# Two graph attention layers and a relational one on one core: the norm taken later in the step, run ends through one pair of products, keys turned once by TensorE

## The chip, the cores and the metric

The kernel runs on one core of one Trainium2 chip. The metric is the device time of one execution in microseconds (us); lower is better. Three timed runs of the kernel before gave 7017.24, 7017.44 and 7030.54 us, a median of 7017.44 us.

## What is computed

Graph of 12,500 nodes with 256 features, 212,500 edges sorted by destination. The reference, cut to what matters:

```python
h = relu(layernorm(x))                          # eps 1e-5
# two GAT convolutions (4 heads of 64), each with a self loop for the first 6,250 nodes;
# src, dst below are the edges with these loops
h = (h @ W).reshape(n, 4, 64)
a_s, a_d = sum(h * att_src, -1), sum(h * att_dst, -1)
e = leaky_relu(a_s[src] + a_d[dst], 0.2)
ex = exp(e - segment_max(e, dst)[dst])
out = segment_sum(h[src] * (ex / segment_sum(ex, dst)[dst]), dst) + b
# elu after each convolution, then
x = x + out
# relational convolution: mean over the edges of each of 8 types, a product by type
h = relu(layernorm(x))
m = segment_sum(h[src] * edge_weight, edge_type * N + dst) / max(count, 1)
x = x + einsum('rnc,rco->no', m, weight) + h @ root + bias
```

## The kernel before, in words

There are four stages, one after the other. `first_nodes` takes the norm of the nodes in 33 groups of 3 x 128 rows and multiplies by W1. Then come `gat(0)`, `gat(1)` and `relations()`, each a loop of 26 turns of 4 steps, 104 steps in all. A step is one chunk of 16 x 128 edges: GpSimd (POOL) gathers their source rows from a table in HBM with 16 indirect DMAs (L572 in the two attention stages, L577 in the last) into one of four slots. A step also belongs to a window of 128 destination nodes that starts at a known row.

In a step of `gat`, VectorE (DVE) takes running maxima of the scores along the runs of equal destination (L1154 to L1162), TensorE (PE) transposes the ends of these runs (`run_ends_over`, L866, four products of 8 columns each: two places in PSUM, each once with `ident` and once with the reversed `rident`), ScalarE (ACT) copies the cuts (`cuts`, L660), DVE scans over the 128 lists (`sequence_maxima`, L1164), ACT writes the sequence in reverse (`flipped`, L664), and PE brings both directions back (`bring_back`, L874, two products). DVE multiplies the gathered rows by their weights in three parts (L1282, tiles 0-4, 5-8, 9-12), ACT does the last three tiles (`share`, L674), and PE adds them up by one-hot products into PSUM (`add_up`, L845). The one-hot of the keys comes from DVE (`compare`, L1120), its transpose from ACT in two passes over 2048 elements (`transposed_onehot`: L634 squares key minus row into `far`, L639 takes relu of 1 minus it). PE uses the transpose for a look-up of the destination scores (`look_up`, L832). Every step also finishes the nodes of the window before it: `scores`, `combine`, `finish` on DVE and `elu` on ACT.

In `gat(1)` the window's nodes get their second norm. `finish` leaves the variance at the end of a step (L1237, L1239); ACT takes the standard deviation in two small instructions at the end of its own step (`deviation`, L711), behind the four copies of `products` (L699); DVE opens the next step with `normalise` (L1241); PE opens it with `transpose_h` (L880), ACT with `transposed_h` (L682). At the end of PE's step `products` multiplies by the eight relation matrices (L899, 16 records of 128x512) and ACT copies the results to `w_y`. In `gat(0)` nothing is normalised: `finish` gives `w_h` directly and a single `product` (L890) stands near the head of the step.

The order on each engine is written out by hand: each engine has its own program, and semaphores tie them. DVE opens a step with L1277 and the maxima of step+1, so it needs the gather of step+1 there. SP (SyncE) issues the loads and stores of a step in one fixed order (L464 to L474): records and scores of step+3 (L427, L428), the keys broadcast to all partitions (L407), own rows, then `store_window`, which in `gat(1)` waits for the transposed nodes (L450) and for the last product's copy (L454) before the next step's records are asked for.

The keys of each chunk must reach all partitions. At the start SP loads the 13,440 pieces of 64 bytes of keys (L385), then nine relation matrices (L388, L389). DVE waits for the keys (L987) before it plans the steps, and cuts them to 16 bits (L1047); after the node stage SP stores them to `short_keys` (L399), in the order list p, tile t. In this order L634 reads every sixteenth element.

## Time and profile before

| | us |
|---|---|
| median of three timed runs | 7017.44 |
| the profiled execution: its own time | 7012.42 |
| its span, first to last instruction | 7010.5 |
| node stage ends, first gather of `gat(0)` | 254.3 |
| first gather of `gat(1)` | 2425.0 |
| first gather of `relations()` | 4904.5 |

| engine | busy us | share of the span |
|---|---|---|
| PE (matmul) | 5113.0 | 73% |
| POOL | 4747.4 | 68% |
| DVE | 4443.6 | 63% |
| ACT | 3575.8 | 51% |

A share is an average over stages that are bound by different things, and POOL's gaps between two gathers (0.30 us each) are not counted as busy. The mean granted TensorE clock over the span is 0.853 of full speed.

### The profile page before, as it was taken

The page shows a single profiled execution, that of the slowest core. Times are in us where ns is not written, and L with a number is a line of the kernel's source. Part 1 is how long each engine was busy: PE and PEld are TensorE (multiplying, and loading weights), DVE is VectorE, ACT ScalarE, POOL GpSimd, SP SyncE. Part 2 cuts the span into 40 slices and gives each one's busy share as a digit, 9 for nine tenths or more (in the row PEclk, how much of TensorE's full clock was granted, in tenths as well). Part 3 has the DMA queues.
Part 4 walks back from the last instruction along what each step waited for, and adds up shares of the span by engine and source line. Part 5 has one row for each costly group of instructions (what it writes and reads, how often), then busy time and mean ns, then how long its engine had stood idle before and what let it go on. Part 6 is the DMA issues. An engine that isn't in the chain of part 4 may idle for free.

```text
span 7010.5 us, 99374 instructions
## 1 busy us (share of the span) xinstructions
PE 5113.0 (73%) x22598; PEld 3355.8 (48%) x22598; DVE 4443.6 (63%) x13323; ACT 3575.8 (51%) x6450; POOL 4747.4 (68%) x5022
## 2 busy tenths in 40 slices
PE   5577777777777578888888888887666666666666
PEld 3344445445445345555555555554444444444444
DVE  5477777777777667666676666665555455555554
ACT  2455555555555456656565666655333333333333
POOL 0477777777777476666666666662777777777776
PEclk9788888888888789999999899898777877787778
DMA  5555555555555466656666666654555555555554
GB/s 125 141 150 148 150 149 148 150 150 148 150 149 147 109 179 190 190 179 190 179 193 183 185 187 185 188 178 142 156 153 150 153 154 152 150 154 154 151 151 139
DMA packets 662639, 1117.97 MB, mean 159 GB/s; under 512 B 270036, under 2 KB 448084, under 8 KB 648916
## 3 DMA queue, kind: packets, MB, share of 16 engines
q0 software_dynamic: 239616, 668.26, 36.6%
q1 hardware_dynamic: 407748, 434.59, 19.5%
q10 hardware_dynamic: 15120, 13.77, 0.6%
q14 instruction: 146, 1.20, 0.1%
q8 instruction: 9, 0.15, 0.0%
HBM read 934.24 MB, written 181.90 MB: 159 GB/s over the span
## 4 chain that ended last, share of the span: by engine, by line
PE 26%; POOL 23%; issue 8%; DVE 5%; ACT 4%; DMA 0%; POOLq 0%; DVEq 0%; SPq 0%; ACTq 0%
POOL shared L577 22%; PE psum L848 11%; PE psum L899 10%; DVE shared L1282 2%; ACT far L634 1%; ACT w_y L699 1%; PE psum L841 1%; PE psum L861 1%; ACT onehot_T L639 1%; PE psum L855 1%; PE psum L870 1%; PE psum L871 0%; DVE run_m L1161 0%; DVE run_f L1160 0%; DVE zz L1158 0%
## 5 line engine op out<-in xcount | busy, mean ns | idle before, releaser
L572 POOL DMA_INDIRECT shared<-node_rows,record x3328 | 3162.3, 950 | 1638.4 <-issue 1005.4
L848 PE MATMUL psum<-shared,onehot 128*128 128x272 f32 (+2 forms) x9984 | 2862.0, 442 | 709.7 <-DVE shared L1366 693.1
L848 PEld LDWEIGHTS psum<-shared,onehot 128*128 128x128 f32 x9984 | 2111.7, 219 | 1266.2 <-DVE shared L1366 746.3
L577 POOL DMA_INDIRECT shared<-relation_rows,row_i x1664 | 1578.9, 949 | 604.0 <-issue 507.1
L634 ACT ACTIVATE far<-win_keys,minus_rows 128x2048 bf16<-128x2048 int16 x317 | 1263.0, 3984 | 53.5 <-DMA win_keys<-short_keys 44.7
L655 ACT ACTIVATE acc_sb<-psum 128x272 f32<-128x272 f32 (+2 forms) x312 | 122.0, 391 | 1954.2 <-PE psum L848 1954.2
L1123 DVE TENSOR_TENSOR onehot<-keyf,psum 128x2048 f32<-128x2048 f32 x315 | 719.1, 2283 | 371.4 <-PE psum L848 371.2
L1282 DVE TENSOR_TENSOR shared<-shared,psum 128x1024 f32<-128x1024 f32 (+1 forms) x624 | 792.5, 1297 | 0.0
L899 PE MATMUL psum<-wrel,w_hT 128*128 128x512 f32 x1696 | 747.1, 593 | 2.6 <-ACT w_hT L689 1.4
L639 ACT ACTIVATE onehot_T<-far,ones 128x2048 bf16<-128x2048 bf16 x317 | 634.6, 2002 | 10.3
L679 ACT ACTIVATE shared<-shared 128x64 f32<-128x64 f32 x2496 | 635.1, 335 | 0.0
L1366 DVE TENSOR_TENSOR shared<-shared,psum 128x1024 f32<-128x1024 f32 (+1 forms) x312 | 398.7, 1306 | 268.4 <-DMA shared<-relation_rows,row_i 268.4
L870 PE MATMUL psum<-ident,run_ends 128*8 128x128 f32 x840 | 226.3, 366 | 433.5 <-DVE run_ends L1162 433.5
L899 PEld LDWEIGHTS psum<-wrel,w_hT 128*128 128x128 f32 x1696 | 322.6, 190 | 366.0 <-issue 356.1
L699 ACT ACTIVATE w_y<-psum 128x512 f32<-128x512 f32 x424 | 253.1, 597 | 420.1 <-PE psum L899 420.1
L883 PE MATMUL psum<-ident,w_h 128*128 128x128 f32 x424 | 98.1, 315 | 504.9 <-DVE w_h L1231 339.2
L883 PEld LDWEIGHTS psum<-ident,w_h 128*128 128x128 f32 x424 | 44.4, 146 | 636.8 <-DVE w_h L1231 384.4
L870 PEld LDWEIGHTS psum<-ident,run_ends 128*8 128x8 f32 x840 | 71.5, 105 | 510.2 <-DVE run_ends L1162 486.5
L1329 DVE SCALAR_TENSOR_TENSOR row_i<-record 128x16 int32<-128x16 int32 x106 | 18.8, 177 | 365.9 <-DMA win_hT<-h_transposed 365.9
L1245 DVE TENSOR_SCALAR w_h<-w_x,w_st 128x256 f32<-128x256 f32 x106 | 45.5, 430 | 318.2 <-ACT w_st L716 317.9
L871 PE MATMUL psum<-rident,run_ends 128*8 128x128 f32 x840 | 234.4, 376 | 0.0
L855 PE MATMUL psum<-acc_sb,sel_now 128*1 128x272 f32 (+2 forms) x624 | 189.4, 384 | 58.2 <-ACT acc_sb L655 58.2
(189 smaller groups left out, 5647.7 us busy)
## 6 DMA issues: line engine op xcount, KB each, us to landing
win_keys<-short_keys SPq DMA_DIRECT2D x320, 512.0 KB, 5.0
relation_rows<-w_y SPq DMA_DIRECT2D x106, 1024.0 KB
shared<-node_rows,record POOLq DMA_INDIRECT x3328
own<-node_rows SPq DMA_DIRECT2D x214, 132.0 KB, 3.0
shared<-relation_rows,row_i POOLq DMA_INDIRECT x1664
node_rows<-w_out SPq DMA_DIRECT2D x106, 132.0 KB
w_x<-in_x SPq DMA_DIRECT2D x107, 128.0 KB, 4.0
h_transposed<-w_hT SPq DMA_DIRECT2D x106, 128.0 KB
```

The costliest lines, as they stand in the source:

```text
L572: g.indirect_dma_start(out=rows[:, u, t, 0:TABLE], out_offset=None, in_=tables[n][:, :], in_offset=bass.IndirectOffsetOnAxis(ap=src_i[:, u ...
L577: g.indirect_dma_start(out=rows[:, u, t, 0:D], out_offset=None, in_=yrows[:, :], in_offset=bass.IndirectOffsetOnAxis(ap=row_i[:, u, t:t + ...
L634: a.activation(far.rearrange("q (t p) -> q t p", p=P), win_keys[:, k, :].rearrange("q (p t) -> q t p", t=TILES), ACT.Square, bias=minus_ro ...
L639: a.activation(onehot_T[:, k, :, :], far.rearrange("p (t m) -> p t m", m=P), ACT.Relu, scale=-1.0, bias=ones[:, 0:1]).then_inc(s.hotT, 1)
L679: last = a.activation(r, r, ACT.Copy, scale=rows[:, u, t, h * HC + HID:(h + 1) * HC])
L699: a.activation(w_y[:, half, q * 512:(q + 1) * 512], bank[q % 2][:, :], ACT.Copy).then_inc(s.copied, 1)
L848: product = t_.matmul(bank[6 + u % 2][:, 0:w], onehot[:, u % 2, t, :], rows[:, u, t, 0:w], start=(t == 0), stop=(t == last))
L870: t_.matmul(place, run_ends[:, u % 2, q, 0:8], ident[:], start=True, stop=False)
L899: last = t_.matmul(bank[q % 2][:, :], w_hT[:, half, c, :], wrel[:, c, 2 * q:2 * q + 2, :], start=(c == 0), stop=(c == 1))
L1123: v.tensor_tensor(onehot[:, u % 2, :, :], keyf[:, u, 1:TILES + 1].unsqueeze(2).to_broadcast([P, TILES, P]), own_iota.unsqueeze(1).to_broad ...
L1282: v.tensor_tensor(r, r, wts_h[:, t0:t1, :].unsqueeze(3).to_broadcast([P, t1 - t0, HEADS, HID]), ALU.mult).then_inc(s.rhs, 1)
L1366: v.tensor_tensor(r, r, wts_e[:, t0:t1].unsqueeze(2).to_broadcast([P, t1 - t0, D]), ALU.mult).then_inc(s.rhs, 1)
```

## The change

- `gat(1)`: `deviation` moves to the head of ACT's step; `normalise` moves behind the three row products on DVE; `transpose_h` moves behind the second part of `add_up` on PE; `transposed_h` moves behind `transposed_onehot` on ACT. The semaphore counts follow.
- `run_ends` becomes one 40-column tile with values in columns 0-7 and cuts in 32-39, so `run_ends_over` is two products instead of four; the reversed sequence is written to partitions 32-39 of `seq`, and `bring_back` is one product with a new constant `from_both`.
- Keys: they are loaded in another order, late in the node stage, cut after it, turned by 14 transposes on PE, copied from PSUM by four instructions on ACT and stored by two DMAs in `gat(0)`'s prologue. They then stand as tile t, list p, and L634's reading and writing become contiguous. The nine relation matrices are loaded in `gat(0)`'s prologue.

```diff
@@ -51,6 +51,8 @@
+KEY_BLOCKS = -(-SHORTS // P)
+KEY_BANKS = ((0, 0, 4), (1, 4, 8), (6, 8, 12), (7, 12, KEY_BLOCKS))
@@ -93,8 +95,9 @@
-    short_keys = dram("short_keys", ((N_CHUNKS + 1) * P, TILES), I16)
+    short_keys = dram("short_keys", (SHORTS, P), I16)
...
+    chunk_keys = short_keys.rearrange("c p -> (c p)").rearrange("(r q) -> r q", q=TILES)
@@ -113,9 +116,10 @@
-        end_cuts = bank[3][0:2 * HEADS, P:2 * P]
+        end_cuts = bank[3][32:32 + 2 * HEADS, 0:P]
...
+        back_both = bank[3][:, 2 * P:2 * P + 2 * HEADS]
@@ -179,8 +183,6 @@
-        long_keys = shared_buffer(SHORTS).bitcast(I32)
-        cut_keys = shared_buffer(SHORTS // 2).bitcast(I16)
@@ -214,10 +216,10 @@
-        run_ends = sb("run_ends", [P, 2, 2, 24])
+        run_ends = sb("run_ends", [P, 2, 88])
...
-        seq = sb("seq", [2 * HEADS, 2, P + 1])
-        seq_r = sb("seq_r", [2 * HEADS, P])
+        seq = sb("seq", [32 + 2 * HEADS, 2, P + 1])
+        from_both = sb("from_both", [32 + 2 * HEADS, 2 * HEADS])
@@ -242,7 +244,15 @@
+        long_keys = w_y[:, 0, 0:SHORTS].bitcast(I32)
+        cut_keys = w_y[:, 1, 0:SHORTS]
+        key_rows = onehot_T[:, :, :, :].rearrange("p k t m -> p (k t m)").bitcast(I16)[:, 0:KEY_BLOCKS * P].rearrange("p (b m) -> p b m", m=P)
...
@@ -382,30 +392,24 @@
-            sp.dma_start(long_keys.rearrange("p (a t) -> p a t", t=TILES),
-                         records.rearrange("(p a) t -> p a t", p=P)[:, :, 1:TILES + 1]).then_inc(s_ends, 16)
-            for r in range(N_REL):
-                sp.dma_start(wrel[:, :, r, :], Wr[r].rearrange("(k p) n -> p k n", p=P)).then_inc(s_rload, 16)
-            sp.dma_start(wrel[:, :, N_REL, :], root.rearrange("(k p) n -> p k n", p=P)).then_inc(s_rload, 16)
...
+            sp.dma_start(long_keys.rearrange("p (c t) -> p c t", t=TILES),
+                         records.rearrange("(c p) t -> p c t", p=P)[:, :, 1:TILES + 1]).then_inc(s_keys, 16)
...
-            sp.wait_ge(s_short, 1)
-            sp.dma_start(short_keys.rearrange("(p a) t -> p (a t)", p=P), cut_keys).then_inc(s_shorts, 16)
...
-            sp.wait_ge(s_shorts, 16)
...
-                             short_keys[bass.ds(r0, P), :].rearrange("a b -> (a b)").partition_broadcast(P)
+                             chunk_keys[bass.ds(r0, P), :].rearrange("a b -> (a b)").partition_broadcast(P)
@@ -455,10 +459,20 @@
                 first = [load_edges(step, step) for step in range(3)]
+                if n == 0:
+                    full = SHORTS // P
+                    sp.wait_ge(s_shorts, 1)
+                    sp.dma_start(short_keys[0:full * P, :].rearrange("(b q) m -> q b m", q=P), key_rows[:, 0:full, :]).then_inc(s_short, 16)
+                    sp.dma_start(short_keys[full * P:SHORTS, :], key_rows[0:SHORTS - full * P, full, :]).then_inc(s_short, 16)
+                    sp.wait_ge(s_short, 32)
                 load_keys(n, 0, 0, first[0])
...
                     load_own(step, step % RING)
+                if n == 0:
+                    for r in range(N_REL):
+                        sp.dma_start(wrel[:, :, r, :], Wr[r].rearrange("(k p) n -> p k n", p=P)).then_inc(s_rload, 16)
+                    sp.dma_start(wrel[:, :, N_REL, :], root.rearrange("(k p) n -> p k n", p=P)).then_inc(s_rload, 16)
                 sp.wait_ge(s.far, 1)
@@ -553,7 +568,12 @@
-                            pattern=[[1, P]], channel_multiplier=1).then_inc(s_const, 1)
+                            pattern=[[1, P]], channel_multiplier=1)
...
+            g.affine_select(out=from_both[:, 0:HEADS], in_=from_both[:, 0:HEADS], compare_op=ALU.not_equal, fill=1.0,
+                            base=0, pattern=[[-1, HEADS]], channel_multiplier=1)
+            g.affine_select(out=from_both[:, HEADS:], in_=from_both[:, HEADS:], compare_op=ALU.not_equal, fill=1.0,
+                            base=-32 - HEADS, pattern=[[-1, HEADS]], channel_multiplier=1).then_inc(s_const, 1)
@@ -631,8 +651,7 @@
-                a.activation(far.rearrange("q (t p) -> q t p", p=P), win_keys[:, k, :].rearrange("q (p t) -> q t p", t=TILES),
-                             ACT.Square, bias=minus_rows[:, bass.ds(step, 1)]).then_inc(s.far, 1)
+                a.activation(far[:], win_keys[:, k, :], ACT.Square, bias=minus_rows[:, bass.ds(step, 1)]).then_inc(s.far, 1)
@@ -663,7 +682,7 @@
-                    a.activation(seq_r[:, :], seq[:, u % 2, P - 1::-1], ACT.Copy).then_inc(s.flip, 1)
+                    a.activation(seq[32:32 + 2 * HEADS, u % 2, 0:P], seq[0:2 * HEADS, u % 2, P - 1::-1], ACT.Copy).then_inc(s.flip, 1)
@@ -710,7 +729,7 @@
-                    act.wait_ge(s.var, step + 2)
+                    act.wait_ge(s.var, step + 1)
@@ -723,7 +742,10 @@
                         step = i * RING + u
-                        transposed_h(step, u % 2)
+                        if n == 0:
+                            transposed_h(step, u % 2)
+                        else:
+                            deviation(step)
                         share(step, u, ACT_TILES[:2])
@@ -731,6 +753,8 @@
+                        if n == 1:
+                            transposed_h(step, u % 2)
@@ -738,17 +762,18 @@
                             products(step, u % 2, 1, 4)
-                            deviation(step)
                         else:
...
                 end = turns * RING
+                if n == 1:
+                    deviation(end)
                 transposed_h(end, 0)
...
                 if n == 1:
-                    deviation(end)
+                    deviation(end + 1)
                     products(end, 0, 0, 4)
@@ -776,6 +801,10 @@
+            act.wait_ge(s_keysT, 1)
+            for b, b0, b1 in KEY_BANKS:
+                last = a.activation(key_rows[:, b0:b1, :], bank[b][:, 0:(b1 - b0) * P].rearrange("p (b m) -> p b m", m=P), ACT.Copy)
+            last.then_inc(s_shorts, 1)
@@ -866,16 +895,13 @@
-                    for q, place in ((1, end_cuts), (0, end_vals)):
-                        t_.matmul(place, run_ends[:, u % 2, q, 0:8], ident[:], start=True, stop=False)
-                        last = t_.matmul(place, run_ends[:, u % 2, q, 8:16], rident[:], start=False, stop=True)
-                    last.then_inc(s.endsT, 1)
+                    place = bank[3][0:32 + 2 * HEADS, 0:P]
+                    t_.matmul(place, run_ends[:, u % 2, 0:40], ident[:], start=True, stop=False)
+                    t_.matmul(place, run_ends[:, u % 2, 40:80], rident[:], start=False, stop=True).then_inc(s.endsT, 1)
...
-                    t_.matmul(back_prev, seq[:, u % 2, 0:P], ident[0:2 * HEADS, 0:HEADS], start=True, stop=True)
-                    t_.matmul(back_next, seq_r[:, :], ident[0:2 * HEADS, HEADS:2 * HEADS],
-                              start=True, stop=True).then_inc(s.back, 1)
+                    t_.matmul(back_both, seq[:, u % 2, 0:P], from_both[:, :], start=True, stop=True).then_inc(s.back, 1)
@@ -908,7 +934,8 @@
                         step = i * RING + u
-                        transpose_h(step, u % 2)
+                        if n == 0:
+                            transpose_h(step, u % 2)
                         run_ends_over(step + 1, (u + 1) % RING)
@@ -920,6 +947,8 @@
                         add_up(n, step, u, range(*DVE_PARTS[1]))
+                        if n == 1:
+                            transpose_h(step, u % 2)
                         pe.wait_ge(s.share, step + 1)
@@ -963,8 +992,16 @@
-            pe.wait_ge(s_rload, 16 * (N_REL + 1))
+            pe.wait_ge(s_short_f, 1)
+            pe.wait_ge(s0.prod, NODE_GROUPS + HALVES)
+            for b, b0, b1 in KEY_BANKS:
+                for k in range(b0, b1):
+                    m = min(P, SHORTS - k * P)
+                    last = t_.transpose(bank[b][0:m, (k - b0) * P:(k - b0 + 1) * P], cut_keys[:, k * P:k * P + m], ident[:])
+            last.then_inc(s_keysT, 1)
...
+                if n == 1:
+                    pe.wait_ge(s_rload, 16 * (N_REL + 1))
@@ -981,10 +1018,9 @@
-            dve.sem_inc(es[1].std, 1)
...
-            dve.wait_ge(s_ends, 16 * 3)
+            dve.wait_ge(s_ends, 16 * 2)
@@ -1044,7 +1080,6 @@
             dve.wait_ge(s_plan, 1)
-            v.tensor_scalar(cut_keys, long_keys, PAD_SHORT, None, ALU.min).then_inc(s_short, 1)
             turns = v.value_load(turns_i[0:1, 1:2], min_val=1, max_val=MAX_TURNS)
@@ -1134,7 +1169,7 @@
-                    return run_ends[:, u % 2, q, :].rearrange("p (a b) -> p a b", a=2)[:, :, 0:HEADS]
+                    return run_ends[:, u % 2, :].rearrange("p (a b) -> p a b", a=2)[:, :, 32 * q:32 * q + HEADS]
@@ -1163,7 +1198,7 @@
-                    v.tensor_tensor_scan(seq[:, u % 2, 1:P + 1], seq_c[:], end_vals, seq[:, u % 2, 0:1], ALU.add, ALU.max).then_inc(s.seqm, 1)
+                    v.tensor_tensor_scan(seq[0:2 * HEADS, u % 2, 1:P + 1], seq_c[:], end_vals, seq[0:2 * HEADS, u % 2, 0:1], ALU.add, ALU.max).then_inc(s.seqm, 1)
@@ -1271,8 +1306,6 @@
                         t = Turn(dve, s.vec, per_vec, step, head.count)
-                        if n == 1:
-                            normalise(step, u % 2)
                         dve.wait_ge(s.exp, step + 1)
@@ -1283,6 +1316,8 @@
                                 sequence_maxima(t, step + 1, nu)
+                        if n == 1:
+                            normalise(step, u % 2)
                         carry_on(t, step, u)
@@ -1372,6 +1407,8 @@
+            dve.wait_ge(s_keys, 16)
+            v.tensor_scalar(cut_keys, long_keys, float(PAD_SHORT), None, ALU.min).then_inc(s_short_f, 1)
```

Not shown: new semaphores, the buffers' old definitions, and a zero fill of `from_both`.

## Rows read from the trace of the kernel before

**Rows 1.** Line query of L572, L577: ns min/median/max, first and last start.

```profile
L572 POOL DMA_INDIRECT shared<-node_rows,record x3328: 943/949/1102, 254.3 to 4806.7; - x196
L577 POOL DMA_INDIRECT shared<-relation_rows,row_i x1664: 942/949/1055, 4904.5 to 6989.5; - x185
```

**Rows 2.** Timeline at the first gather of gat(1): start, us, what [idle before <- releaser].

```profile
2425.00 0.95 POOL L572 DMA_INDIRECT shared<-node_rows,record  x1 [78.69 <-DMA win_ad<-a_dst_parts]
```

**Rows 3.** Waits of POOL, windows 2560:4700 and 4700:4920: total us, times, longest.

```profile
POOL shared L572 <- DMA win_ad<-a_dst_parts: 282.9, 90, 5.3
...
POOL shared L577 <- DVE row_i L1329: 96.9, 1, 96.9
```

**Rows 4.** Line query of L1277, which opens DVE's step, by stage.

```profile
L1277 DVE COPY psum<-shared x104: 255/261/270, 284.8 to 2384.8; 128x64 f32<-128x64 f32 x104
...
L1277 DVE COPY psum<-shared x104: 246/261/264, 2456.1 to 4848.9; 128x64 f32<-128x64 f32 x104
```

**Rows 5.** Chain of waits within gat(1), one step: start us, us, what.

```profile
3504.29 0.60 ACT w_y L699
...
3509.07 3.80 PE psum L848 x10
...
3513.94 3.31 PE psum L848 x14
...
3520.26 6.88 PE psum L899 x16
```

**Rows 6.** Timeline of the same step of gat(1).

```profile
3505.34 0.41 DVE L1245 TENSOR_SCALAR w_h<-w_x,w_st 128x256 f32<-128x256 f32 x1 [3.05 <-ACT w_st L716]
3505.67 0.26 DVE L1277 COPY psum<-shared 128x64 f32<-128x64 f32 x1
...
3510.78 4.00 ACT L634 ACTIVATE far<-win_keys,minus_rows 128x2048 bf16<-128x2048 int16 x1
...
3514.81 2.00 ACT L639 ACTIVATE onehot_T<-far,ones 128x2048 bf16<-128x2048 bf16 x1
```

**Rows 7.** Timeline within gat(0): one step, and the turn of the loop.

```profile
1313.22 0.26 DVE L1277 COPY psum<-shared 128x64 f32<-128x64 f32 x1
...
1316.04 0.63 PE L870 MATMUL psum<-ident,run_ends 128*8 128x128 f32 x2
1316.46 0.64 PE L871 MATMUL psum<-rident,run_ends 128*8 128x128 f32 x2
...
1332.56 0.26 DVE L1277 COPY psum<-shared 128x64 f32<-128x64 f32 x1
...
1356.17 0.27 DVE L1277 COPY psum<-shared 128x64 f32<-128x64 f32 x1 [3.25 <-issue]
```

**Rows 8.** Windows: busy us of PE, PEld, DVE, ACT, POOL; granted clock; DMA.

```profile
3500.00:4000.00 500.00, 426.57 (x1751) 257.33 (x1750) 339.63 (x1047) 302.46 (x632) 327.98 (x346) 0.92 0.63 187
...
5300.00:5600.00 300.00, 193.35 (x868) 137.46 (x867) 153.91 (x330) 112.61 (x90) 227.09 (x240) 0.79 0.53 152
```

**Rows 9.** Timeline of the start and of the end of the node stage.

```profile
8.66 2.20 SPq L385 DMA_DIRECT2D shared<-in_edge_records  x1
...
26.71 0.27 DVE L996 MEMSET ends<- 1x256 f32 x1 [26.71 <-DMA shared<-in_edge_records]
...
47.98 1.03 DVE L1047 TENSOR_SCALAR shared<-shared 128x1680 int16<-128x1680 int32 x1
...
228.95 0.46 SPq L376 DMA_DIRECT2D shared<-in_x  x1
...
233.40 1.08 DVE L1066 BATCH_NORM_STATS2 n_st<-shared 128x6 f32<-128x256 f32 x3
...
242.64 0.18 DVE L1055 TENSOR_TENSOR n_adp<-shared,n_adp 128x12 bf16<-128x12 f32 x1
```

**Rows 10.** The same timeline, start of gat(0).

```profile
261.46 3.96 ACT L634 ACTIVATE far<-win_keys,minus_rows 128x2048 bf16<-128x2048 int16 x1 [18.18 <-DMA win_keys<-short_keys]
...
277.55 0.27 DVE L1158 TENSOR_TENSOR zz<-z,shared 128x64 f32<-128x64 f32 x1 [9.04 <-DMA shared<-node_rows,record]
```

6 lines of the change are left out of this document (5 added, 1 removed).

## The prediction

> **What bounds the kernel now.** I read the busy table first (PE 73%, POOL 68%: no engine is full), then cut the span at the stages, and in each asked what sets the pace of a step. The line query of the gathers dates the stages: `gat(0)` gathers from 254.3 us, `gat(1)` from 2425.0, `relations()` from 4904.5 [rows 1, 2]. POOL sat idle 78.69 us before the first gather of `gat(1)`, so the last one of `gat(0)` ended at 2346.3: 2092.0 us for 104 steps, 20.12 us per step. In `relations()` it is (6989.5 + 0.95 - 4904.5) / 104 = 20.06. In `gat(1)` it is (4806.7 + 0.95 - 2425.0) / 104 = 22.91, and there POOL waits for the next step's records in 90 of some 92 steps, 282.9 us in all, about 3.1 per step [rows 3]. So 20.1 us is what 16 gathers cost POOL in any stage, `gat(0)` and `relations()` run at it, and `gat(1)` runs on something slower.
>
> What that is, the chain of waits of one step shows. PE's relation products start at 3520.26 and last 6.88; the group before them ended at 3504.27, just ahead of the last copy [rows 5]. PE to PE the step is 22.87 us, and it is PE nearly throughout, but for 4.80 us from 3504.27 to the first row sum at 3509.07. In that gap stand the last copy, the two small instructions of the deviation, `normalise` (DVE waited 3.05 us for it, since 3502.29), and only then DVE's maxima and first row product [rows 6]. The mean step is (4848.9 - 2456.1) / 103 = 23.23 us [rows 4]: this is longer than 22.87 as some steps meet a lower granted clock.
>
> In `gat(0)` compute is a little slower than the gathers, (2384.8 - 284.8) / 103 = 20.39 us per step [rows 4], and so ends 2.7 steps behind them; the backlog is paid once, at the end of the stage. A plain step there takes 19.34 us, but where the loop turns DVE stands 3.25 us for nothing that the profile shows (issue), and that step takes 23.61, 4.27 more [rows 7]. That happens once in four steps and matters below.
>
> **`gat(1)`, the norm.** After the change DVE needs nothing from ACT to open a step. Its head starts at 3502.29 instead of 3505.67; from there to the first row sum it took 3.40 us (3505.67 to 3509.07), so the sum can start at 3505.7, 3.4 us earlier. PE is free from 3504.27 and has only the run ends before it. The two transposes (0.44 us, inside the 4.80 before) now stand behind the second part: +0.5. The first sum's ten records took 3.80 us, 0.38 each, where fourteen warm ones took 3.31, 0.236 each [rows 5]; the 4.8 us gap before them is what precedes the slow ones, so I expect 2.4 instead of 3.8: -1.4. One product less in `bring_back` gives 0.25, and PE then waits some 0.4 for the reversed sequence, as ACT's shares now start behind the deviation. Sum: 22.87 - 3.4 + 0.5 - 1.4 - 0.25 + 0.4 = 18.7 us per plain step.
>
> What is late next? `normalise` stands behind the third row product and ahead of `carry_on`; it costs DVE the same 0.41 [rows 6], while DVE would otherwise wait for PE's pick. `transposed_h` stands behind both passes of the transposed one-hot. PE opens its step at E (the end of the products); ACT then ends the deviation at about E+1.1, three shares and the reversal at E+4.8, and the two passes at E+8.8 if each takes 2 us, so the node transposes are copied by E+9.2 while PE reaches its products at E+12: 2.8 us of cover. SP now waits for them 2 us longer before it stores them, but the records of the next step wait for the end of the products anyway. POOL's slots give 8 us more: the gathers of step+3 begin 8.4 us after a product group ends (3512.67 for 3504.27 in the timeline) and take 20.1, and the maxima need them some 37 us after it.
>
> The turn of the loop is hidden now, since the 3.25 us lie beside DVE's wait of 3.05 for the deviation. Without that wait it shows as it does in `gat(0)`: +4.3 in one step of four [rows 7]. Four steps: 4 x 18.7 + 4.3 = 79.1, or 19.8 each. That is below 20.12, so the gathers become the bound. As both are so near, I take 20.2. Bounds for the step: 20.06 (POOL, `relations()`), and 22.87 (nothing gained).
>
> Stage time if bound by gathers: 104 x 20.12 = 2092.5 to the end of the last gather, 3.2 for it to land (in the first step the sixteenth ended near 274.4 and its reader started at 277.55 [rows 10]), 18.0 until the head of step 103, and from there to the first gather of `relations()` 55.0 (now 4904.5 - 4848.9 = 55.6 [rows 1, 4], less about 0.6 for the run ends). Sum 2168.7, plus 8 for the 0.08 above the floor: 2177. Now it is 4904.5 - 2425.0 = 2479.5. Gain 302.
>
> **`gat(0)`, run ends and the reading of the keys.** Four transposing products stand between the maxima and the node product, the pitch of one is 0.42 (1316.04 to 1316.46 [rows 7]); two go, 0.85 us, on the path PE, pick, carry, scores. A wider weight tile (40 columns for 8) costs at most the difference between a load of 128 and of 8 columns, 0.1 us each. Turn: 3 x 19.34 + 23.61 - 4 x 0.8 = 78.4, 19.6 per step, below 20.12: bound by gathers. Stage: 2092.0 + 3.2 + 18.0 + (2425.0 - 2384.8 - 0.8) = 2152.6 against 2170.7. Gain 18. Bounds: 0, if compute stays at 20.39; 20.
>
> The pass over the keys takes 4.00 us, the second pass over as many elements 2.00 [rows 6]. They differ in the type read and in the stride. I take the stride and 2.0 afterwards. It hides behind other work in each stage (above), and in `relations()` the gathers set the pace, so it gives nothing by itself. The Trainium skill, "ScalarE: Activation LUTs", "What ACT_TABLE_LOAD costs", gives about 280 ns + 0.833 ns per element whatever the function, 1.99 us here; the second pass agrees with 2.00, the first does not with 4.00. By that rule the pass would have nothing to lose by its stride, and the change would leave it at 4.0; that is the second rival below.
>
> **Start.** DVE waited for the keys until 26.71 us [rows 9]. Now it waits for two small loads and the constants, about 7.4: 19.3 us earlier, and 0.9 more as the cut (1.03) leaves the place ahead of the nodes. All 33 groups shift by 20.2. But the keys are now asked for just ahead of the last group's rows: at 228.95 - 20.2 = 208.8. Their issue takes 2.2 us and their 13,440 pieces of 64 bytes stand in front of the rows of that group. Before, from issue to DVE's start took 26.71 - 8.66 = 18.05 us, with 0.8 MB of other loads in front; the DMA view puts some 10 us of it on the keys. The rows then land near 222 instead of 213, so the group is 9 us late (6 to 15 by these two). Node stage end: 20.2 - 9 = 11.2 earlier. The first records no longer wait for the keys' store: about 1.5 more. Gain 12.7 (5 to 17).
>
> The serial chain that is new (cut 1.0, 14 transposes 4.6, four copies 2.5, store 4.4, broadcast 6) takes 19 us from 242.8 [rows 9]; before, the keys were there 18.6 us after it [rows 10]. The first maxima wait for gathers until 277.55, which covers it by some 10 us: nothing. The relation matrices (2.4 MB) share the DMA engines with the first gathers; only the landing of the first could slip by a microsecond or two. `relations()`: nothing.
>
> **Sum.** 302 + 18 + 13 = 333. The profiled execution took 7012.4, so 6679; the median of the runs stands 5.0 above it: 6684 us.
>
> **Rivals.** *PE and DVE stay the bound of `gat(1)`.* If each first sum still runs at 0.38 per record, a step is 20.1 and a turn 84.7, 21.2 per step: +1.0 x 104 = +104, 6788. For it: PE still waits about 1 us near the head, and any jitter between two paces so near each other costs. Against: the gap shrinks from 4.8 to about 1.4. Chance 20%. The granted clock is 0.92 in `gat(1)` with PE busy 85% and 0.79 in `relations()` with 64% [rows 8]. The Trainium skill, "TensorE: Matmul & The Clock Gate", "What's actually happening", says that the throttled clock is the default and activity lifts it; these rows go the same way.
>
> *The pass over the keys stays at 4.0.* Then the look-up, reached at E+9.5, waits until E+10.8: 1.3 us per step, 20.0 and 21.1 with the turn: +94, 6778. Chance 7%.
>
> *The gain goes elsewhere or is larger:* start at its best and no loss between the paces gives 6669; small waits up to 20.6 give 6725. These are part of the forecast.
>
> *Slower than before.* PE falls to its lower level (1.2 GHz) for most of `gat(1)` because it now stands still where the gathers bind it. At half speed the products take 13.8 instead of 6.9 and 32 row sums 0.38 to 0.45 instead of 0.236, together some 12 us per step: about 31, +8 per step against 23.23, +820 in all, 7500 and more. It decides from the point where more than a third of the step is at that level (4.5 of 12 us). Against it stand the same rows: more work goes with a higher clock. Chance 2%.
>
> **How the numbers follow.** Forecast 6684, 71%, own range 6665 to 6725; the two cases near 6780 27%; slower 2%. Range 6650 to 6785. A difference of 0.2% (14 us) is about what a measurement can tell. Faster by more than that 0.97, within it 0.01, slower 0.02.
>
> **What would show it.** In the new trace: L634's heir at 2.0 us; no DVE wait for the deviation; first sum in `gat(1)` within 2 us of the products; a DVE issue gap of about 3 us once in four steps; POOL without waits for records in `gat(1)`, gathers in 20.1 per step; first gather of `gat(0)` near 242, and a wait of DVE near 213 to 222 for the last rows. The forecast is wrong if POOL still waits in most steps of `gat(1)`, or if PE waits for `w_hT` at its products.

## The result and the profile after

The changed kernel takes 6647.9 us (median of 4 runs, 6645.9 to 6651.1) against 7017.4 us before: a ratio of 0.947, 95% interval 0.945 to 0.949. The gain is 370 us; the forecast was 333, and its time, 6684, is 36 us too high. The measured time lies 2 us below the range.

The busy table, the granted clock and two of the costliest groups, from the page of the profiled execution after:

```profile
span 6644.0 us, 96893 instructions
...
PE 4835.8 (73%) x21352; PEld 3193.3 (48%) x21352; DVE 4420.8 (67%) x13323; ACT 3002.0 (45%) x6456; POOL 4734.9 (71%) x5025
...
PEclk9788888888888879999999999997887887887788
...
POOL 40%; issue 14%; PE 6%; DMA 2%; DVE 1%; SPq 1%; ACT 0%; POOLq 0%; DVEq 0%; ACTq 0%
...
L654 ACT ACTIVATE far<-win_keys,minus_rows 128x2048 bf16<-128x2048 int16 x317 | 632.9, 1996 | 53.7 <-DMA win_keys<-short_keys 39.5
L658 ACT ACTIVATE onehot_T<-far,ones 128x2048 bf16<-128x2048 bf16 x317 | 634.6, 2002 | 10.3
```

POOL now leads the chain that ended last, and the first pass over the keys takes as long as the second: 1996 ns for 4.00 us [rows 6]. The gathers date the stages as before [rows 1, 2]. From the line queries of the gathers (ns min/median/max, first and last start), and the timeline of POOL:

```profile
L592 POOL DMA_INDIRECT shared<-node_rows,record x3328: 942/946/1098, 243.5 to 4469.1; - x196
L597 POOL DMA_INDIRECT shared<-relation_rows,row_i x1664: 942/946/1060, 4544.9 to 6624.3; - x185
```

```profile
2386.05 0.94 POOL L592 DMA_INDIRECT shared<-node_rows,record  x1 [58.89 <-DMA win_ad<-a_dst_parts]
4544.85 0.94 POOL L597 DMA_INDIRECT shared<-relation_rows,row_i  x1 [74.83 <-DVE row_i L1364]
```

| us | before | forecast | after | after: us per step of gathers |
|---|---|---|---|---|
| start, to the first gather | 254.3 | 241.6 | 243.5 | |
| `gat(0)`, first gather to first gather | 2170.7 | 2152.6 | 2142.6 | 20.04 |
| `gat(1)` | 2479.5 | 2177 | 2158.8 | 20.04 |
| `relations()` | 2106.0 | 2106 | 2099.2 | 20.00 |

(After: (2386.05 - 58.89 - 243.5) / 104 = 20.04 and (4469.1 + 0.94 - 2386.05) / 104 = 20.04.) POOL's waits in `gat(1)`, where it had waited 282.9 us for the next records [rows 3], from its waits in 2560 to 4540:

```profile
POOL shared L592 <- issue: 455.1, 1494, 0.3
POOL shared L592 <- DMA win_ad<-a_dst_parts: 9.5, 31, 0.3
```

31 waits of 0.3 us are the ordinary gap between two gathers. One step of `gat(1)`, from the timeline (start, us, engine and line):

```profile
3505.14 7.03 PE L925 MATMUL psum<-wrel,w_hT 128*128 128x512 f32 x16
...
3510.02 0.18 DVE L1274 BATCH_NORM_AGGREGATE w_st<-w_st 128x2 f32<-128x6 f32 x1 [0.16 <-DVE w_st L1272]
3510.12 0.24 DVE L1310 COPY psum<-shared 128x64 f32<-128x64 f32 x1
...
3513.50 2.49 PE L877 MATMUL psum<-shared,onehot 128*128 128x264 f32 x10 [0.76 <-DVE shared L1315]
...
3516.72 2.00 ACT L654 ACTIVATE far<-win_keys,minus_rows 128x2048 bf16<-128x2048 int16 x1
...
3517.14 0.39 DVE L1280 TENSOR_SCALAR w_h<-w_x,w_st 128x256 f32<-128x256 f32 x1
...
3523.52 7.03 PE L925 MATMUL psum<-wrel,w_hT 128*128 128x512 f32 x16
```

DVE's head follows its own aggregate with no wait; the norm (L1280) stands 7 us later; the first sum starts 1.3 us after the products (4.8 before [rows 5]) and takes 2.49 us instead of 3.80. PE to PE this step is 18.38 us, forecast 18.7. DVE now waits for the gathers:

```profile
DVE zz L1193 <- DMA shared<-node_rows,record: 62.6, 43, 2.1
DVE psum L1270 <- ACT psum L728: 60.9, 50, 1.7
```

(waits of DVE, 3000 to 4000). The window answers to [rows 8]: the granted clock of `gat(1)` rose from 0.92 to 0.97.

```profile
3500.00:4000.00 500.00, 448.99 (x1904) 270.11 (x1903) 390.25 (x1226) 299.83 (x725) 378.47 (x400) 0.97 0.71 213
```

The timeline of the start, for [rows 9, 10]:

```profile
208.57 0.46 SPq L399 DMA_DIRECT2D w_y<-in_edge_records  x1
209.08 10.81 SPq L386 DMA_DIRECT2D shared<-in_x  x1
...
223.44 1.08 DVE L1101 BATCH_NORM_STATS2 n_st<-shared 128x6 f32<-128x256 f32 x3 [10.84 <-DMA shared<-in_x]
...
243.47 1.10 POOL L592 DMA_INDIRECT shared<-node_rows,record  x1 [236.14 <-DMA win_ad<-a_dst_parts]
```

The keys' many small pieces hold up SP: the issue of the next load, normally 0.46 us, takes 10.81, and DVE waits 10.84 for its rows. The forecast had this wait at 9.

### The profile page after: what moved, and what is told of

Its sections match the earlier page's. It is cut to its first block, busy times and chain, and to the rows that moved or that the text cites. A ratio compares the mean times of both kernels' runs of the same rounds, so it can differ in the third digit from the quotient of the medians.

```text
span 6644.0 us, 96893 instructions
## 1 busy us (share of the span) xinstructions
PE 4835.8 (73%) x21352; PEld 3193.3 (48%) x21352; DVE 4420.8 (67%) x13323; ACT 3002.0 (45%) x6456; POOL 4734.9 (71%) x5025
## 4 chain that ended last, share of the span: by engine, by line
POOL 40%; issue 14%; PE 6%; DMA 2%; DVE 1%; SPq 1%; ACT 0%; POOLq 0%; DVEq 0%; ACTq 0%
POOL shared L597 23%; POOL shared L592 16%; PE psum L877 3%; PE psum L925 2%; DMA win_ad<-a_dst_parts 1%; DMA shared<-node_rows,record 1%; DVE shared L1315 0%; SPq L419 0%; SPq L416 0%; PE psum L890 0%; ACT w_y L718 0%; PE psum L884 0%; PE psum L870 0%; SPq L431 0%; SPq L459 0%
## 5 line engine op out<-in xcount | busy, mean ns | idle before, releaser
L877 PE MATMUL psum<-shared,onehot 128*128 128x272 f32 (+2 forms) x9984 | 2812.1, 434 | 763.6 <-DVE shared L1401 685.4
L877 PEld LDWEIGHTS psum<-shared,onehot 128*128 128x128 f32 x9984 | 2058.8, 214 | 1285.7 <-DVE shared L1401 738.6
L654 ACT ACTIVATE far<-win_keys,minus_rows 128x2048 bf16<-128x2048 int16 x317 | 632.9, 1996 | 53.7 <-DMA win_keys<-short_keys 39.5
L899 PE MATMUL psum<-ident,run_ends 128*40 128x128 f32 x420 | 111.5, 358 | 460.3 <-DVE run_ends L1197 460.1
L899 PEld LDWEIGHTS psum<-ident,run_ends 128*40 128x40 f32 x420 | 37.7, 136 | 571.7 <-DVE run_ends L1197 571.7
L1364 DVE SCALAR_TENSOR_TENSOR row_i<-record 128x16 int32<-128x16 int32 x106 | 18.7, 177 | 381.0 <-DMA win_hT<-h_transposed 381.0
L916 PE MATMUL psum<-w2x,w_hT 128*128 128x264 f32 x424 | 224.7, 685 | 1.3 <-ACT w_hT L706 1.3
L890 PE MATMUL psum<-carry,first_row 1*128 1x272 f32 (+2 forms) x624 | 220.7, 433 | 0.0
```

The source lines that it names most:

```text
L654: a.activation(far[:], win_keys[:, k, :], ACT.Square, bias=minus_rows[:, bass.ds(step, 1)]).then_inc(s.far, 1)
L877: product = t_.matmul(bank[6 + u % 2][:, 0:w], onehot[:, u % 2, t, :], rows[:, u, t, 0:w], start=(t == 0), stop=(t == last))
L916: last = t_.matmul(bank[half][:, 0:TABLE], w_hT[:, half, c, :], wx[1][:, c, :], start=(c == 0), stop=(c == 1))
```

## The experiments

**The three parts alone.** Each is the kernel before with one part of the diff, of which the main lines are shown. Stage times come from one profiled execution each; the same program of `gat(0)` took 2170.7 us in the kernel before and 2175.9 in the norm alone, so differences of some 5 us between stages carry nothing.

The norm alone:

```
 # gat(1), PE: transpose_h behind the second part; DVE: normalise behind the third row
 # product, ahead of carry_on; ACT: deviation ahead of the shares, transposed_h behind the one-hot
...
-                    act.wait_ge(s.var, step + 2)
+                    act.wait_ge(s.var, step + 1)
-            dve.sem_inc(es[1].std, 1)
```

> The kernel before with the norm's move alone (deviation, normalise, transpose_h, transposed_h later); run ends and keys as before. Theory (the norm's wait was the bound of gat(1), gathers are next): gat(1) goes from 22.9 to 20.1-20.4 us per step, its stage from 2479 to 2165-2195 us, start and gat(0) unchanged; about 6700-6730 us in all. Rival (the gain needs the shorter key pass too, as the look-up otherwise waits for the transposed one-hot): gat(1) near 21.2 per step, about 6810.

6697.8 us (6678.3 to 6704.1), ratio 0.954 (0.953 to 0.956). `gat(1)` takes 2165.7 us, 20.05 per step. The norm alone brings nearly all of the stage's gain, as the theory had it, and the shorter pass over the keys isn't needed for that.

The run ends alone:

```
-                    for q, place in ((1, end_cuts), (0, end_vals)):
-                        t_.matmul(place, run_ends[:, u % 2, q, 0:8], ident[:], start=True, stop=False)
-                        last = t_.matmul(place, run_ends[:, u % 2, q, 8:16], rident[:], start=False, stop=True)
+                    t_.matmul(place, run_ends[:, u % 2, 0:40], ident[:], start=True, stop=False)
+                    t_.matmul(place, run_ends[:, u % 2, 40:80], rident[:], start=False, stop=True)
...
+                    t_.matmul(back_both, seq[:, u % 2, 0:P], from_both[:, :], start=True, stop=True).then_inc(s.back, 1)
```

> The kernel before with one pair of run end products and one bring-back product alone. Theory by the prediction's term: 0.85 us per step leave gat(0)'s path, which turns gather bound, -18 us; in gat(1) the first row sum waits for DVE's first row product and not for the run ends, so only the bring-back's 0.25 counts, -26: about 6970. Rival (the four products stood on the path of gat(1) too): 1.1 us per step there, -115 and -18: about 6885.

7055.1 us (7053.1 to 7057.0), ratio 1.006 (1.004 to 1.008): slower. `gat(0)` gains 26.6 us (2144.1 for 2170.7), but `gat(1)` loses 77.4 (2556.9). Theory and rival both had a gain there. The keys alone:

```
+                    last = t_.transpose(bank[b][0:m, (k - b0) * P:(k - b0 + 1) * P], cut_keys[:, k * P:k * P + m], ident[:])
...
-                a.activation(far.rearrange("q (t p) -> q t p", p=P), win_keys[:, k, :].rearrange("q (p t) -> q t p", t=TILES),
...
+                a.activation(far[:], win_keys[:, k, :], ACT.Square, bias=minus_rows[:, bass.ds(step, 1)]).then_inc(s.far, 1)
```

> The kernel before with the keys' part alone (late load, 14 transposes, contiguous key pass, relation matrices later). Theory: start 11 us earlier, key pass 2.0 instead of 4.0 us and worth little: 0-5 us in gat(0), 0-10 in gat(1): 6990-7006. Rival (ACT's four microseconds were on a path in every step of gat(0)): gat(0) turns gather bound by this alone, another 18 off: about 6980 or less. The median length of one gather tells whether its shortening from 949 to 946 ns in the changed kernel comes with this part (less strided reading by ACT beside POOL) or not.

7020.4 us (10 runs, 7006.1 to 7031.1), ratio 1.001 (1.000 to 1.002), where the theory had 6990 to 7006. The start is 12.9 us shorter (first gather at 241.4), and `gat(1)` 21 longer (2500.5) at a granted clock of 0.90 in 2600 to 4400, before 0.93. So two parts, of which neither adds work to a step, make `gat(1)` slower when they stand alone. In sum the parts give -316 + 41 + 6 = -269, each median beside the 7014.1 of the kernel before on the same chip; together they give -370. Of the 101 us between these, 98 are the 77 and the 21 that two of the parts cost `gat(1)` alone: in the changed kernel the gathers set the pace of that stage and cover them.

**The keys asked for earlier.** The changed kernel with one DMA moved:

```
             for b in range(HALVES):
                 load(b, b)
+            sp.dma_start(long_keys..., records...).then_inc(s_keys, 16)
...
-            # the same issue, ahead of the last group's rows
```

> The changed kernel with the load of the keys moved from ahead of the last node group to right behind the first two loads, as the kernel before has it, but with nobody waiting for it at the start. Theory: DVE's wait of 10.84 us for the last group's rows goes, first gather of gat(0) at about 233 instead of 243.5, all later stages as in the changed kernel: about 6638 us. Rival (the 13,440 pieces then hold up the third and fourth group's rows instead): the wait moves to the start of the node stage and little or nothing is gained, 6645-6650.

6636.2 us (6635.3 to 6638.0), ratio 0.946 (0.945 to 0.948): 12 us below the changed kernel (theory: 6638) and the fastest kernel here. The timeline has the first gather at:

```profile
232.38 1.10 POOL L592 DMA_INDIRECT shared<-node_rows,record  x1 [225.05 <-DMA win_ad<-a_dst_parts]
```

11.1 us earlier than in the changed kernel; the 10.8 us of the blocked issue are gone and nothing came in their place.

**Half of the gathers**, to see the pace of the computing alone. One run each, whose output is of half the edges. The step is read from DVE's heads, first to last start over 103 steps, since POOL gathers the first steps ahead without waiting and its own mean, first gather to last over 104, comes out 0.3 to 0.5 us too short:

```
-                        for t in range(TILES):
+                        for t in range(8):
```

The kernel before:

> The kernel before with 8 gathers per step instead of 16 (tiles 8 to 15 keep zeroed or old rows, so the output is not the reference's; all computing stays). The gathers then cost 10 us per step and compute alone sets the pace. Theory: gat(0) at 20.4 per step, gat(1) at 22.9-23.2, as they were compute bound; relations() well under 20. Rival (a part of these steps is due to the gathers' traffic): gat(1) clearly below 22.9.

6591.0 us. The line query of L1279, DVE's head, in `gat(0)` and `gat(1)`:

```profile
L1279 DVE COPY psum<-shared x104: 258/264/271, 279.0 to 2301.8; 128x64 f32<-128x64 f32 x104
L1279 DVE COPY psum<-shared x104: 258/261/264, 2366.6 to 4744.1; 128x64 f32<-128x64 f32 x104
```

`gat(1)` goes at 23.08 us per step, with all gathers at 23.23 [rows 4]: computing binds it. `gat(0)` goes at 19.64, where the theory had 20.4 and the kernel with all gathers shows 20.39 [rows 4]: its computing alone would have kept up with the gathers. At the turn of its loop DVE stands 1.4 us here (median of 25 turns) and 3.25 there, which is 0.46 of the 0.75 us; the rest isn't explained. The changed kernel:

> The changed kernel with 8 gathers per step, the same way. The prediction's working gives 18.7 us for a plain step of gat(1) and 4.3 more where the loop turns, 19.8 in the mean, and 19.6 for gat(0). Theory now, as the trace of the changed kernel shows 0.35 us of issue at the turn of gat(1) and about 3.3 at that of gat(0): gat(1) at 18.5-18.9 per step with no long step, gat(0) at 19.5. Rival: gat(1) at 19.8 or more, and the gathers only just hid it.

6092.6 us. Its head, L1312, in the two stages:

```profile
L1312 DVE COPY psum<-shared x104: 258/264/274, 268.1 to 2285.4; 128x64 f32<-128x64 f32 x104
L1312 DVE COPY psum<-shared x104: 232/238/275, 2345.1 to 4246.1; 128x64 f32<-128x64 f32 x104
```

`gat(1)` goes at 18.46 us per step, where the forecast had 19.8 (18.7 and a quarter of 4.3) and the theory 18.5 to 18.9; `gat(0)` at 19.59, forecast 19.6. The turn of the loop in `gat(1)`, and two plain steps behind it, on DVE's timeline:

```profile
3305.89 0.28 DVE L1312 COPY psum<-shared 128x64 f32<-128x64 f32 x1 [0.34 <-issue]
...
3324.11 0.24 DVE L1312 COPY psum<-shared 128x64 f32<-128x64 f32 x1
...
3342.48 0.24 DVE L1312 COPY psum<-shared 128x64 f32<-128x64 f32 x1
```

At the turn DVE stands 0.34 us, not 3.25. In `gat(0)` of the changed kernel it still stands:

```profile
1329.61 0.27 DVE L1310 COPY psum<-shared 128x64 f32<-128x64 f32 x1 [2.98 <-issue]
```

What holds DVE there, the DMA view shows. It lists a queue of its own for instructions. In 1300 to 1500 us, within `gat(0)`, it moves blocks of 8 KB, first in the changed kernel, then in the kernel before (packets, MB, share):

```profile
q14 instruction: 13, 0.11, 0.1%
q14 instruction: 11, 0.09, 0.1%
```

In 3300 to 3500, within `gat(1)`, the view of neither kernel has this line: no instructions are fetched. Over all of `gat(0)` there are five blocks to a turn, and in each of the 25 turns one of them lands 1.5 to 1.7 us before DVE's head. This lag stays at 1.3 to 1.7 us in all kernels here, while the pause itself is between 1.4 and 4.6. The blocks don't name the engine that they are for, but a lag so steady beside a pause so varied reads as DVE waiting for instructions, in the one loop that fetches them again at each turn. Why `gat(0)` fetches and `gat(1)` doesn't is not shown.

**Does the length of the loop's body set that gap?**

```
+                        if n == 1:
+                            for _ in range(4):
+                                dve.sem_inc(s_passed, 1)
                         carry_on(t, step, u)
```

> The changed kernel with half of the gathers (8 of 16 blocks of rows in each step, the others zero, so its output is of half the edges), and in gat(1) four more semaphore increments per step in DVE's program, which nobody waits for: 16 more instructions per turn of the loop. Without them gat(1) was bound by compute at 18.13 us per step, the whole 6092.7. Theory (DVE pays for the turn where the loop's body is longer than some number of instructions: 328 records per turn in gat(0), which pays, 327 in gat(1), which doesn't): after each branch in gat(1) DVE's next instruction comes over 3 us later instead of 0.3, 25 times, the step is 18.9 to 19.2, the whole 6170 to 6210. Rival (it is the place of the loop in the program, or what else DVE queues at the turn, not its length): the branch to the next instruction stays near 0.3 us and the whole time within 15 us of 6093.

6092.6 us, 18.46 us per step, the same short gap, and again no instructions fetched in 3300 to 3500: 16 instructions more don't change it.

**Why are the run ends alone slower?** Two of its steps, in the chain of waits of the run ends alone (start, us, what), and the windows cut where the granted clock changes (busy us of PE, PEld, DVE, ACT, POOL; clock; DMA):

```profile
3503.28 6.88 PE psum L903 x16
...
3514.96 4.77 PE psum L855 x10
...
3527.11 6.88 PE psum L903 x16
```

```profile
3513.30:3520.10 6.80, 6.22 (x16) 3.87 (x16) 4.35 (x7) 6.09 (x13) 3.37 (x4) 0.50 0.96 305
3520.10:3537.20 17.10, 14.32 (x62) 8.24 (x60) 11.31 (x44) 8.16 (x19) 12.83 (x15) 1.00 0.47 138
```

In each step PE works at its lower level (1.2 GHz) from just before the first sum until after it, 6.8 us of 23.8; the ten records take 4.77 us, before 3.80 [rows 5]. Over 2600 to 4400 the granted clock is 0.86, before 0.93. A first try to hold it up, with two products of 8 columns ahead of the pair:

```
+                    t_.matmul(bank[3][0:2 * HEADS, P:2 * P], run_ends[:, u % 2, 0:8], ident[:], start=True, stop=False)
+                    t_.matmul(bank[3][0:2 * HEADS, P:2 * P], run_ends[:, u % 2, 40:48], rident[:], start=False, stop=True)
```

> e2 (one pair of run end products, one bring-back) with two more small products of 8 columns set ahead of the pair, whose results nobody reads: PE works as long there as in the kernel before. Theory (e2 was slower because PE's granted clock fell in gat(1), 0.915 to 0.851, once it stood still longer): clock back near 0.91, gat(1) 23.62 to 22.9 or a little less per step, about 6980 us in all. Rival (something else of the new form, such as the copy into partitions 32 to 39 or the 40-column product, costs the 0.7 us): gat(1) stays at 23.6 or gets longer by 0.4, 7055 or more.

7100.7 us (7096.3 to 7102.5), ratio 1.012 (1.010 to 1.014), clock still 0.86, `gat(1)` unchanged (2556.8), and `gat(0)` slower by 43 us (2187.2): my theory that those two products had kept the clock up fell. The second try puts work into the long waits, in the kernel before:

```
+                        if n == 1:
+                            for _ in range(5):
+                                t_.matmul(bank[6 + u % 2][:, 384:512], ident[:], ident[:], start=True, stop=True)
                         transpose_h(step, u % 2)
+                        # and the same five once more
                         run_ends_over(step + 1, (u + 1) % RING)
```

> The kernel before with five 128-column products, read by nobody, set into PE's wait for the norm and five more into its wait for the run ends, in gat(1) alone. Theory (clock): PE no longer stands still for over a microsecond, the first row sum runs at 0.24 us per record in nearly all steps instead of 0.25 to 0.43, granted clock of gat(1) above 0.95, its step 21.9-22.3 instead of 22.9: about 6910-6950 us. Rival (the slow first sum is not due to the standstill): step 22.9 or longer by the filling, 7015-7060.

6900.3 us (6892.0 to 6902.7), ratio 0.983 (0.982 to 0.985): ten useless products per step make the kernel 115 us faster (theory: 65 to 105). The windows of the kernel before, and of the filled one:

```profile
2600.00:4400.00 1800.00, 1537.59 (x6400) 929.63 (x6399) 1231.25 (x3822) 1091.70 (x2265) 1187.98 (x1250) 0.93 0.62 186
```

```profile
2600.00:4400.00 1800.00, 1678.70 (x8343) 1100.31 (x8344) 1295.60 (x4000) 1140.62 (x2378) 1241.11 (x1310) 1.00 0.64 195
```

That it is the clock, the kernel before shows without any filling. Two steps in a row, cut from one start of the relation products to the next:

```profile
3475.22:3497.23 22.01, 18.30 (x84) 11.00 (x83) 14.87 (x47) 13.97 (x29) 13.12 (x14) 1.00 0.61 182
3497.23:3520.10 22.87, 19.77 (x83) 11.96 (x82) 16.59 (x54) 13.97 (x29) 16.18 (x18) 0.93 0.65 195
```

Of 96 steps of its `gat(1)` (the fifth to the hundredth), 22 run at 2.4 GHz throughout and take 22.00 us in the mean; the other 74 hold a stretch at 1.2 GHz and take 23.45. In the filled kernel all 96 run at 2.4 GHz, at 22.01. In the run ends alone none does, and a step takes 23.89. In the keys alone 16 do; these take 21.64, 0.36 less than before, but 48 of its steps spend 6.8 us at 1.2 GHz, where the kernel before has 25 such steps. That is how a shorter pass over the keys made the stage 21 us longer.

The same filling with the run ends' pair:

> The kernel before with the run ends through one pair of products, as in the slower part run, and in gat(1) ten more 128-column products per step in two of PE's waits, as in the filled kernel before. Theory (the pair of products costs nothing itself; PE stands still a little longer per step, a larger share of each step falls to the lower clock level, and that alone makes a step 23.6 us instead of 22.9): with the clock held up the step falls to 21.8 less what the pair saves, 21.0 to 21.7, granted clock of gat(1) above 0.97, whole time 6785 to 6880, some 200 us or more below the kernel with the pair alone (7055) and below the filled kernel before (6900). Rival (the pair or the bring-back is itself slower on the path of gat(1)): the filling gives what it gave before, 111 us of gat(1), so about 6940, above the filled kernel before, even with the clock at 0.97 or more.

6874.3 us (6872.2 to 6887.0), ratio 0.980 (0.978 to 0.982), 181 below the pair alone. `gat(1)` falls from 2556.9 to 2377.2. The whole time is as the theory had it, but a step (21.97) is above its 21.0 to 21.7, and the pair, which was to save up to 0.8 there, saves nothing against the filled kernel before (21.84). Its chain of waits names what came in its place:

```profile
3499.91 6.02 PE psum L903 x14
...
3512.87 4.03 ACT far L641
3516.92 2.01 ACT onehot_T L646
...
3521.42 6.88 PE psum L903 x16
```

Once the clock is up, ACT's pass of 4.03 us over the keys is on the path. So of the 77 us that the pair costs alone in `gat(1)`, holding the clock takes away all but 13 (2377.2 against 2364.6 with the same filling), and the rest stands beside this pass. What exactly in the pair lets the clock fall is open.

**The changed kernel with the four products back:**

```
-                    t_.matmul(place, run_ends[:, u % 2, 0:40], ident[:], start=True, stop=False)
+                    for q, place in ((1, end_cuts), (0, end_vals)):   # as before
...
```

> The changed kernel with the old four products for the run ends: norm and keys alone. Theory (run ends give their gain in gat(0), where compute was the slower by little, and almost nothing in gat(1), where the gathers bind once the norm is moved): gat(0) ends 20 us later behind its gathers and loses some 33 us in all, gat(1) loses 5 to 8, so 6680 to 6692 against 6648. Rival (with the norm moved the pair costs clock in gat(1), where the granted clock was 0.96 with it and 0.97 without, and gives nothing): the loss in gat(0) alone, below 6680, or no loss at all if the later end of gat(0) is made up behind it.

6679.4 us (6678.8 to 6686.0), ratio 0.953 (0.951 to 0.954), 31.5 above the changed kernel: 36.4 in `gat(0)` (2179.0 against 2142.6), 1.4 in `gat(1)`, less a start that was 5.5 us shorter, for a reason that isn't known. The theory had 33 us in `gat(0)`, but also 5 to 8 in `gat(1)`; that the pair gives nothing there is what the rival had, and the granted clock over 2600 to 4400 is 0.99 here against 0.97 with the pair. So in the changed kernel the pair is worth its share of `gat(0)` alone.

**The strided pass back in the changed kernel:**

```
-                a.activation(far[:], win_keys[:, k, :], ...)
+                a.activation(far.rearrange("q (t p) -> q t p", p=P), win_keys[:, k, :].rearrange("q (p t) -> q t p", t=TILES), ...)
```

> The changed kernel with ScalarE's pass over the keys reading its input at a stride of 16 elements again (the keys stay as the change lays them, so this reads them in another order and the one-hot is of other edges). Theory (the stride alone made the pass 3.99 us, and the time has cover from the gathers): the pass takes 3.9 to 4.0 us, gat(1) still follows the gathers at 20.04 to 20.15 per step, whole time 6645 to 6665. Rival, as in the prediction (the look-up of onehot_T then waits 1.3 us in each step of gat(1) and the turn adds): about 21.1 per step, some 90 us more, 6740. If the pass stays at 2.0 us the type of its output or input, not the stride, had made the difference.

6692.1 us (6689.1 to 6694.6), ratio 0.954 (0.952 to 0.956), 44 above the changed kernel. The pass takes 4.03 us again, so the stride alone made it slow. Its chain in `gat(1)`:

```profile
3516.36 1.91 ACT shared L698 x8
...
3519.86 4.03 ACT far L654
...
3523.91 2.01 ACT onehot_T L658
...
3525.97 0.56 PE psum L870 x16
...
3528.41 6.88 PE psum L925 x16
```

and what PE waits for in 2560 to 4440:

```profile
PE psum L870 <- ACT onehot_T L658: 134.7, 92, 1.5
```

1.46 us in each step, where the second rival of the prediction had 1.3, and a step of 19.97 us (3508.44 to 3528.41), where it had 20.0. Its 21.1 with the turn did not come, for the turn costs nothing here: 20.40 per step on the gathers, `gat(1)` 2205.9 against 2158.8. Both expectations missed the size: there is no full cover, and half the loss that the rival named. Why it is 20.40 and not the gathers' 20.04, the clock shows again. Two steps in a row:

```profile
3528.25:3548.23 19.98, 17.48 (x77) 10.48 (x76) 15.59 (x50) 14.10 (x29) 14.72 (x16) 1.00 0.69 208
3548.23:3569.78 21.55, 19.09 (x77) 11.58 (x76) 17.29 (x55) 14.10 (x29) 16.28 (x18) 0.92 0.72 215
```

Of 96 steps, 65 run at 2.4 GHz throughout and take 19.98 us; 31 hold a stretch at 1.2 GHz and take 21.53. A step of 19.98 makes up almost nothing against gathers of 20.04, so what the slow steps lose stays lost. The changed kernel has 25 slow steps of 96 and recovers, since its other steps can go down to 18.37. The norm alone has the strided pass too and stays at 20.05 per step: it has 21 slow steps, and its others can go down to 19.57. Why they are 0.4 us shorter there than beside the pair isn't settled.

## Why the prediction was right, and where it missed

The time came out 36 us below the forecast. The terms that failed are the pace of 20.12 us per step, taken for the gathers of all stages (measured 20.04, 20.04 and 20.00: 22 us), and the 8 us added because computing and gathers were thought to be 0.3 us per step apart, which rested on the wrong step about the turn of the loop.

- **What bounds `gat(1)`, and what the norm gives: right.** The serial head was the bound, moving the norm removed it, the gathers took over, POOL's waits went. 302 us forecast, 321 measured. The plain step was forecast 18.7 and took 18.38, the first sum 2.4 and 2.49.
- **The turn of the loop: wrong.** The step "without that wait it shows as it does in `gat(0)`: +4.3" carried a gap seen in one loop into another. With half of the gathers `gat(1)` ran at 18.46 per step with a gap of 0.34 us. The margin below the gathers was 1.6 us per step and not 0.3, and so the 8 us for "both are so near" had nothing to stand on. In `gat(1)` of the kernel before DVE waits for the deviation in every step, which would hide such a gap and is no evidence that there is one; its cost had to be bounded by zero too. The trace of the kernel before could have told: its instruction queue is busy at each turn of `gat(0)` and silent in `gat(1)`.
- **The floor of the gathers: mis-sized.** The term 20.12 came from `gat(0)` of one execution. It holds 3.9 us of waits for records in that stage (POOL in the gathers of `gat(0)`), and this execution had gathers of 949 ns median [rows 1] where the one after has 946. That is no effect of the change: kernels with any one of its parts, and the kernel before with the filling alone, show 946 or 947, while the filled kernel with the pair of run ends had 949 in its profiled execution, 6887.0 us, and its other three runs took 6872 to 6876. POOL is busy 4747.4 us before, 4734.9 after: 12.5 us of the miss lie here. At 20.04 instead of 20.12 the two stages lose 8.4 and 8.5 us more, `relations()` 5.5 more at 20.00. With the 8 of the allowance that makes 30 of the 36 us; the ends of the stages give 1.4 to 1.7 each, the start takes back 1.9, and the last 3 us are the step from the profiled execution to the median, forecast 5.0 as before and measured 2.0.
- **`gat(0)`, run ends: right in kind.** Forecast 18, measured 28 in the changed kernel, of which 8 are the floor. "Bound by gathers" is what half of the gathers confirms. That its 19.59 meets the forecast of 19.6 is luck: between the two kernels with half of the gathers the step falls by 0.05 us only (19.64 to 19.59), or by 0.3 when the pause at the turn (1.4 and 2.5 us) is taken out of both, and not by the 0.8 that the run ends were given. That computing there is "a little slower than the gathers" holds only beside all gathers.
- **The pass over the keys: right.** Forecast 2.0, measured 1996 ns. "It gives nothing by itself" held for the keys alone, but in the changed kernel, beside the pair, it is worth 44 us, as cover that the shorter step needs. The rule from the Trainium skill, "ScalarE: Activation LUTs", "What ACT_TABLE_LOAD costs", gives 1.99 us for this many elements whatever the function; the contiguous pass agrees (1996 ns), the strided one took 4.03 in the run that changed nothing else.
- **The start: right within 2 us**, with its mechanism: 12.7 forecast, 10.8 measured.
- **The clock: right in sign, not seen in size.** I took 1.4 us per step for the first sum from rows at both levels. The filled kernels show how much of the old `gat(1)` was this: 115 us of 2480 (2364.6 with the clock at 1.00). For two of the parts alone it decided the sign of the result.
- **The range** left 34 us below the forecast, less than the terms that all leaned on 20.12 could give together: one execution's gather pace enters 312 steps, 0.08 us of it is 25 us.

## What to carry to other kernels

A pause of an engine at a loop's turn belongs to that loop: where the trace hides it behind a wait, look whether the instruction queue moves anything in that stage, and bound the pause by zero as well as by the other loop's figure. A pace read from one execution and multiplied by hundreds of steps carries that execution's own deviation into every stage at once; widen the range by it, below too. And parts of a change don't add: here -316, +41 and +6 make -370, since what two of them cost `gat(1)` alone is covered once the third has handed the stage to the gathers. A part that only shortens work around a waiting TensorE can lose more to the clock than it saves; compare the steps with and without a stretch at 1.2 GHz before blaming the instructions.

## What the runs showed that I had not expected

- Two products and one bring-back fewer per step made the kernel 41 us slower alone, as 6.8 us of each 23.8 us step then ran at 1.2 GHz; ten useless products of 128 columns per step made the kernel before 115 us faster at a granted clock of 1.00. The Trainium skill, "TensorE: Matmul & The Clock Gate", "What's actually happening", says that activity lifts the clock from a throttled default; these runs agree.
- DVE's gap at the loop's turn in `gat(0)` has a median of 3.2 to 3.5 us in every kernel with all gathers, 2.5 in the changed kernel and 1.4 in the kernel before with half of them, and ends some 1.6 us after a block of instructions has landed. In `gat(1)`, where no instructions are fetched, it is 0.34 in every kernel whose DVE doesn't wait there for the deviation, and 16 more instructions don't change that.
- 13,440 pieces of 64 bytes held up the queue's next issue for 10.81 us. Asked for 200 us earlier they cost nothing.
- Gathers take 949 ns in the median in two of the profiled executions and 946 or 947 in all others, whatever the kernel: some 13 us over 4992 gathers.
